# One block for a four-stage transformer and state-space kernel, with each stage's first operands made as the last stage ends

## The chip, the core and the metric

The kernel runs on one NeuronCore of a Trainium2 chip. Its time is the device time of the core in microseconds (us). Five engines work side by side and meet only through semaphores: TensorE (PE), VectorE (DVE), ScalarE (ACT), GpSimd (POOL) and SyncE (SP), which here does nothing but issue DMAs, wait, and clear semaphores.

## The reference

Four residual layers on 4 sequences of 512 tokens with 512 features, each on the layer norm of the tokens. All weights are float32.

```python
def reference(...):
    x = hidden_states                                   # (4, 512, 512)
    x = x + attention(_layernorm(x), Wq, bq, Wk, bk, Wv, bv, Wo, bo, five gates)
    x = x + ffn(_layernorm(x), gate_w, up_w, down_w, three scales)
    x = x + mixer(_layernorm(x), in_proj_w, gate_proj_w, out_proj_w, conv_w, ...)
    x = x + ffn(_layernorm(x), the same weights and scales)
    return x

def ffn(x):                                             # 512 -> 1536 -> 512
    y = silu(x @ fp8(gate_w) * gate_scale) * (x @ fp8(up_w) * up_scale)
    return y @ fp8(down_w) * down_scale

def mixer(h):                                           # 512 -> 1024 -> 512
    proj, gate = h @ in_proj_w.T, sigmoid(h @ gate_proj_w.T)
    X = silu(causal convolution of proj over 4 tokens)
    dt = softplus(per-head sum of X * dt_w + dt_b)
    s[l] = exp(-exp(A_log) * dt[l]) * s[l-1] + dt[l] * Bp * X[l]     # scan over tokens
    return ((Cp * s + Dp * X) * gate) @ out_proj_w.T

def attention(x):                                       # 16 heads of 32 features
    s = q @ k.T / sqrt(32)
    s = s - penalty(norm of k) + bonus(entropy of softmax(s)) + order bonus
          + gate * (mean(s) - s) * 0.1 - gate * mean|s[j+1] - s[j]| * 0.1
    return (softmax(s) @ v) @ Wo.T + bo
```

## The kernel before

The program is four calls one after another: `attention()`, `ffn("ffn1")`, `mixer()`, `ffn("ffn2")`. Tokens stay in SBUF in `XB`. Each call is a *phase* (lines 125 to 137): it takes its own semaphores and buffers, opens a block in which each engine has its own instruction list, and at the end of the block every engine meets the others in a barrier, four of them clear the phase's semaphores (line 135) and they meet once more (line 136). Inside a phase all order comes from semaphore waits that are written out by hand; there is no scheduler.

Precision: a float32 operand is split into a high part, rounded to the fp32r format, and a low part, the remainder. ScalarE makes the high part by a copy, VectorE (for tokens and hidden values) or GpSimd (for weights) makes the low part by a subtraction. A product with tokens is then two matmuls (`nH`, `nL`) or three in the mixer, where the weights are split too (`wH`, `wL`).

*Attention* ends with the last token parts of the output projection (`output`, line 436) on TensorE, which add up in PSUM, and a residual on VectorE (`finish`, line 821). In between, `layernorm_turn` (line 170) transposes the first sequence's normalised tokens into four PSUM banks for the next phase. During attention the FFN weights are rounded to fp8 values and stored in DRAM as `ffn_q`, 12 tiles of 768 KB, each with a gate, an up and a down part of 256 KB.

*FFN* (lines 1104 to 1316): for each sequence, for each of 12 tiles, `up` does 16 matmuls (8 for the gate half, 8 for the up half, line 1178) and `down` 8 (line 1193). ScalarE applies SiLU (line 1246), VectorE multiplies and splits (lines 1277 to 1285). At the phase's start SP loads all 12 weight tiles (lines 1148 and 1150), ScalarE and VectorE split the tokens of sequence 0 (`high`, line 1236; `low`, line 1256), and then `up` may begin. In the last sequence `turn` (line 1208) transposes the tokens for the mixer. `ffn1` loads the first mixer weights from DRAM after its own tiles (`load_next`).

*Mixer* (lines 1319 to 1829): 32 steps, 8 tiles of 128 channels for each of 4 sequences. A step's projection `project_both` is 12 matmuls for the input half and 12 for the gate half (lines 1408 to 1410). Weights come through two source slots: SP loads tile p (line 113), ScalarE makes its high part (`split_high`, line 1533), GpSimd its low part (`split_low`, line 1808). SP may load tile p when the low part of tile p-2 is made. At the phase's start ScalarE does `split_high(0)`, the token high parts (line 1539) and `split_high(1)`; VectorE clears `mix_sg` (line 1731), after which SP writes eight mask rows into it (line 1391) and only then loads tile 2. In step p ScalarE's list is: first tap of the convolution (line 1584), `split_high(p+2)`, tanh of the gate half (line 1622, semaphore `gated`), tanh for SiLU (line 1629). TensorE's gate half of tile p waits for `gated` of tile p-1, since both use one PSUM bank.

Of the kernel before, what the change touches and what calls it, by code (L numbers as in the profile page):

```python
# [26 lines left out]
P = 128  # L27
# [36 lines left out]
def hybrid_layers(nc, x, wq, wk, wv, wo, w_gate, w_up, w_down, w_in, w_mg, w_out, cols, rows,  # L64
                  identity, head_mask, group_mask, key_pos, out):
    ctx = ExitStack()
    with ctx:
# [27 lines left out]

        row_terms = sb("row_terms", [ROW_TERMS, SEQ], F32R)
# [10 lines left out]
        def mix_source(p):  # L107

            return wreg[:, 2 * KT * P * (p % 2):2 * KT * P * (p % 2 + 1)].rearrange("p (m n) -> p m n", m=2)

# [31 lines left out]
        LN_SEMS = ["x_stats", "moments", "rstd", "normed"]  # L142

# [20 lines left out]
        def layernorm_turn(pe, ph, to, ks=range(KT)):  # L164

            for k in ks:
                for t in range(TT):
                    if k == 0:
                        pe.wait_ge(ph["normed"], t + 1)
                    pe.transpose(bank[to[k]][:, t * P:(t + 1) * P], ph["N"][:, t, k * P:(k + 1) * P], ident[:, :])  # L170


        def attention():
# [65 lines left out]
            def prob_bank(m):  # L239
# [11 lines left out]
            sems += [f"x_in{b}" for b in range(BATCH)] + [f"w_in{j}" for j in range(3)] + [f"kept{j}" for j in range(3)]  # L251
            bufs = {"OT": ([P, 2, GROUPS, SEQ], F32), "qdk": ([P, 3, SEQ], F32), "k32": ([P, SEQ], F32),
                    "tmp": ([P, 6, SEQ], F32R), "Qs": ([P, 3, HG, SEQ], F32R),
                    "Ks": ([P, 3, HG, SEQ], F32R), "Ds": ([KSTK, 2, HG, SEQ], F32R), "E": ([P, 2, SEQ], F32),
# [5 lines left out]
            with phase("att", sems, bufs) as (ph, block):  # L260
# [52 lines left out]
                @block.sync  # L313
                def _(sp):
# [32 lines left out]
                    def reload(b):  # L347
# [3 lines left out]
                        sp.dma_start(XB[:, b], x[b].rearrange("(t p) n -> p t n", p=P)).then_inc(ph[f"x_in{b}"], 16)  # L351
# [58 lines left out]
                    for j in range(3):  # L410
                        sp.wait_ge(ph[f"kept{j}"], 16 * FT)

                @block.tensor
                def _(pe):
# [234 lines left out]
                @block.scalar  # L649
                def _(act):  # L650
# [46 lines left out]
                    for n in range(NS + LAG + 2):  # L697
# [49 lines left out]
                        if n == NS + 10:  # L747
                            layernorm_scalar(act, ph, load=False)

                @block.vector  # L750
                def _(dve):
# [191 lines left out]
                    for t in LAST:  # L943
                        finish(NO + t)

                @block.gpsimd
                def _(pool):
# [65 lines left out]
                    def residual(u):  # L1013
                        b, t = divmod(u, TT)
                        pool.wait_ge(ph[f"x_in{b}"], 16)
# [88 lines left out]
        def ffn(name, turned, load_next=None):  # L1104

            last = load_next is None
            sems = LN_SEMS + [f"w_in{i}" for i in range(FT)] + ["turn", "n_high", "n_low", "gate_mm", "up_mm", "silu", "hid", "h_high", "h_low",
                              "down", "down_end", "scaled", "sum_pool", "sum_dve", "next_w", "stored", "scale_in", "w_up0", "w_down0"]
            bufs = {"wf": ([P, FT, 3, 512], F32R), "N": ([P, TT, DM], F32), "nH": ([P, KT, SEQ], F32R),
                    "nL": ([P, KT, SEQ], F32R), "h32": ([P, 2, SEQ], F32),  # L1110
                    "hH": ([P, 3, SEQ], F32R), "hL": ([P, 3, SEQ], F32R),
                    "scale": ([P, 512], F32)}
            with phase(name, sems, bufs) as (ph, block):
# [25 lines left out]
                def turn_bank(b, k):  # L1139
                    return bank[turned[k] if b == 0 else k]  # L1140

# [3 lines left out]
                @block.sync  # L1145
# [740 lines left out]
```

## Time and profile before

| | |
|---|---|
| time, median of 3 runs (lowest, highest) | 1538.74 us (1538.58, 1542.55) |
| the profiled execution's own time | 1538.01 us |
| its span in the profile | 1535.7 us |
| TensorE busy | 1465.7 us, 95% |
| VectorE, ScalarE, GpSimd busy | 1054.6, 775.0, 491.4 us |
| mean granted TensorE clock | 0.981 of full |

The stages lie in the span as follows: attention to 657 us, the first FFN from 662 to 933, the mixer from 939 to 1256, the second FFN from 1261 to the end. The span is 2.3 us shorter than the execution's own time; that difference lies around the span.

A row of the timeline gives the start, the duration, the engine, the source line, the operation and its operands; in square brackets the time for which the engine sat idle before it and what released it. fp32r matmuls follow one another before the earlier one has left the array, so the distance of two starts is shorter than a duration.

### The profile page before, as it was taken

The numbers are of one execution on the slowest core, as the hardware profiler recorded it, in microseconds if no ns is written. First come the engines' busy times: TensorE is split into PE (matmuls) and PEld (weight loads), VectorE is DVE, ScalarE is ACT, GpSimd is POOL, SyncE is SP. The second block draws the span as 40 slices with busy tenths as digits, with TensorE's granted clock in tenths as the row PEclk, the third lists the DMA queues.
The fourth block names the chain that finished last, engine by engine and source line by source line (L and its number), as shares of the span: only waits on it lengthen the run. The fifth ranks groups of instructions, "written<-read, shape, count | busy, mean of one in ns | idle before, by whom it ended". The sixth has DMA issues, their size and how long they took to land. (4 is left out here: it accounts for less than half of the span.)

```text
span 1535.7 us, 20505 instructions
## 1 busy us (share of the span) xinstructions
PE 1465.7 (95%) x6816; PEld 1016.5 (66%) x6816; DVE 1054.6 (69%) x1993; ACT 775.0 (50%) x1675; POOL 491.4 (32%) x544
## 2 busy tenths in 40 slices
PE   6799999999999999989999998999999879999998
PEld 3455545555555554468888886777777758888886
DVE  6778888888888888344554546788888874545444
ACT  2678888788888878612122123655555632121210
POOL 4566667666664330200110104333323310101010
PEclk9789999999999999999999999999999989999999
DMA  9977776676666550071000001000000014000000
GB/s 288 118 130 115 115 129 104 104 136 109 108 109 115 67 68 10 29 273 63 1 1 1 0 1 55 28 1 1 1 0 1 1 65 189 28 1 28 1 28 28
DMA packets 64983, 101.70 MB, mean 66 GB/s; under 512 B 5588, under 2 KB 26844, under 8 KB 64880
## 3 DMA queue, kind: packets, MB, share of 16 engines
q1 hardware_dynamic: 64448, 99.62, 31.7%
q10 hardware_dynamic: 432, 0.79, 0.3%
q8 instruction: 55, 0.90, 0.3%
q14 instruction: 48, 0.39, 0.1%
HBM read 48.59 MB, written 13.63 MB: 41 GB/s over the span
## 5 line engine op out<-in xcount | busy, mean ns | idle before, releaser
L1178 PE MATMUL bank<-ffn_nH,ffn_wf 128*128 128x512 f32 x768 | 301.7, 393 | 10.2 <-DMA ffn_wf<-ffn_q 10.1
L1178 PE MATMUL bank<-ffn_nL,ffn_wf 128*128 128x512 f32 x768 | 301.2, 392 | 0.0
L1246 ACT ACTIVATE ffn_h<-bank,col 128x512 f32<-128x512 f32 x96 | 66.2, 690 | 402.7 <-PE bank L1178 402.7
L1277 DVE SCALAR_TENSOR_TENSOR ffn_h<-bank,col,ffn_h 128x512 f32<-128x512 f32 x96 | 72.1, 751 | 266.3 <-PE bank L1178 266.3
L1121 POOL TENSOR_TENSOR X<-X,ffn_N 128x512 f32<-128x512 f32 x28 | 35.5, 1300 | 558.4 <-DVE ffn_N L1267 558.4
L745 ACT ACTIVATE att_PT<-bank,coef 128x512 f32<-128x512 f32 x256 | 174.6, 685 | 64.3 <-PE bank L492 63.1
L899 DVE SCALAR_TENSOR_TENSOR att_E<-bank,att_nmax,att_E 128x512 f32<-128x512 f32 x256 | 189.7, 741 | 2.9 <-ACT att_E L703 2.4
L828 DVE TENSOR_REDUCE att_nmax<-bank 128x1 f32<-128x512 f32 x256 | 174.5, 682 | 12.3 <-PE bank L464 11.9
L703 ACT ACTIVATE att_E<-bank,att_nmax 128x512 f32<-128x512 f32 x256 | 175.4, 685 | 10.1 <-DVE att_nmax L828 10.0
L476 PE MATMUL bank<-att_Ds,att_Qs 96*128 96x512 f32 x256 | 170.5, 666 | 6.2 <-DVE att_Ab L894 3.3
L1178 PEld LDWEIGHTS bank<-ffn_nH,ffn_wf 128*128 128x128 f32 x768 | 145.6, 190 | 41.7 <-DMA ffn_wf<-ffn_q 11.3
L1178 PEld LDWEIGHTS bank<-ffn_nL,ffn_wf 128*128 128x128 f32 x768 | 145.7, 190 | 30.5
L1193 PE MATMUL bank<-ffn_wf,ffn_hH 128*128 128x512 f32 x384 | 150.1, 391 | 0.0
L1193 PE MATMUL bank<-ffn_wf,ffn_hL 128*128 128x512 f32 x384 | 149.5, 389 | 0.0
L417 PE MATMUL bank<-X,wreg 128*128 128x512 f32 x256 | 137.9, 630 | 0.8 <-ACT X L674 0.8
L516 PE MATMUL bank<-att_PT,wreg 128*32 128x512 f32 x512 | 134.7, 605 | 0.0
L522 PE MATMUL bank<-att_PT,ones 128*32 128x512 f32 x512 | 134.7, 605 | 0.0
L894 DVE TENSOR_REDUCE att_Ab<-bank 128x1 f32<-128x512 f32 x116 | 79.9, 689 | 72.8 <-PE bank L476 71.4
L464 PE MATMUL bank<-att_Ks,att_Qs 96*128 96x512 f32 x256 | 108.2, 424 | 12.1 <-DVE att_E L899 6.3
L1408 PE MATMUL bank<-mix_nH,mix_wH 128*128 128x512 f32 x256 | 102.2, 399 | 12.1 <-DVE mix_nL L1662 6.4
L716 ACT ACTIVATE bank<-bank 128x512 f32<-128x512 f32 x140 | 81.6, 583 | 47.7 <-PE bank L476 47.4
L492 PE MATMUL bank<-att_Qs,att_Ks 100*128 100x512 f32 x256 | 104.4, 412 | 0.3 <-DMA att_Qs<-att_rl 0.2
(178 smaller groups left out, 2860.5 us busy)
## 6 DMA issues: line engine op xcount, KB each, us to landing
ffn_wf<-ffn_q SPq DMA_DIRECT2D x22, 768.0 KB, 12.9
att_Ks<-att_tmp SPq DMA_DIRECT2D x48, 256.0 KB, 5.8
att_Ds<-att_tmp SPq DMA_DIRECT2D x48, 256.0 KB, 6.1
att_Qs<-att_tmp SPq DMA_DIRECT2D x45, 256.0 KB, 10.2
ffn_q<-wreg SPq DMA_DIRECT2D x36, 256.0 KB, 10.7
X<-x SPq DMA_DIRECT2D x8, 1024.0 KB, 5.5
out<-X SPq DMA_DIRECT2D x16, 256.0 KB, 2.0
wreg<-w_gate SPq DMA_DIRECT2D x12, 256.0 KB, 2.9
```

The lines of the kernel that those rows point to most:

```text
L417: mm = pe.matmul(at(f"{name}{G}")[:, :], att_w[:, "qk".index(name), k, features(G)], nT(G)[:, k, :], start=(k == 0), stop=(k == KT - 1))
L464: pe.matmul(score_bank(n)[:, :], ph["Qs"][0:KSTK, g % 3, h, t * P:(t + 1) * P], ph["Ks"][0:KSTK, g % 3, h, :], start=True, stop=True).then ...
L476: pe.matmul(bank[DIFF][:, :], ph["Qs"][0:KSTK, g % 3, h, t * P:(t + 1) * P], ph["Ds"][:, g % 2, h, :], start=True, stop=True).then_inc(ph[ ...
L492: pe.matmul(prob_bank(m)[:, :], ph["Ks"][0:KALL, gm % 3, h, k * P:(k + 1) * P], ph["Qs"][0:KALL, gm % 3, h, :], start=True, stop=True).the ...
L516: pe.matmul(to[HD * h:HD * (h + 1), :], V[:, gm % 2, k, HD * h:HD * (h + 1)], ph["PT"][:, (m + e) % NPT, :], start=(k == 0), stop=(k == TT ...
L522: last = pe.matmul(to[o:o + HD, :], ones32[:, :], ph["PT"][:, (m + e) % NPT, :], start=(k == 0), stop=(k == TT - 1), tile_position=(0, o))
L703: act.activation(ph["E"][:, n % 2, :], score_bank(n)[:, :], ACT.Exp, bias=ring("nmax", n), accum_out=ring("Z", n))\
L745: act.activation(ph["PT"][:, m % NPT, :], prob_bank(m)[:, :], ACT.Exp, scale=coef[:, C_A:C_A + 1]).then_inc(ph["prob"], 1)
L828: dve.tensor_reduce(ring("nmax", n), score_bank(n)[:, :], AX, ALU.max, negate=True)\
L899: dve.scalar_tensor_tensor(out=ph["E"][:, n % 2, :], in0=score_bank(n)[:, :], scalar=ring("nmax", n), in1=ph["E"][:, n % 2, :], op0=ALU.ad ...
L1178: mm = pe.matmul(bank[2 * j + i % 2][:, :], w[:, k, :], part[:, k, :], start=(k == 0 and part is ph["nH"]), stop=(k == KT - 1 and part is ...
L1193: mm = pe.matmul(bank[4 + t][:, :], part[:, (b * FT + i) % 3, t * P:(t + 1) * P], ph["wf"][:, i, 2, :], start=(i == 0 and part is ph["hH"] ...
```

## The change

Semaphores of all stages are taken once, and the whole program is one block. The barriers and the clearing at a stage's end are gone. Buffers that two stages share are now fixed ones: `ring_q` and `ring_k` (attention's `Qs` and `Ks`) and `halves` (attention's `tmp`). In them lie the FFN's split tokens, some of its weight tiles, and the mixer's split tokens and some of its weight tiles; `mix_tile` and `ffn_tile` say where. The FFN's tiles 0 and 1 are loaded in the stage before it, tiles 2 to 11 once the stage before has finished its residual. In place of the barriers stand waits on the earlier stage's semaphores.

```diff
         def phase(name, sems, buffers, tag=""):
             with ExitStack() as stack:
-                ph = {n: stack.enter_context(nc.semaphore(f"{name}_{n}{tag}")) for n in sems}
+                ph = dict(sems)
                 ph.update({n: sb(f"{name}_{n}{tag}", shape, dt, stack) for n, (shape, dt) in buffers.items()})
-                with nc.Block() as block:
-                    yield ph, block
-                for i, n in enumerate(sems):
-                    (nc.sync, nc.scalar, nc.vector, nc.gpsimd)[i % 4].sem_clear(ph[n])
-                nc.all_engine_barrier()
+                yield ph
...
+        def ffn_tile(first, i):
+            ring, w = first
+            if i < 2:
+                return halves[:, 3 * i:3 * i + 3]
+            if i < 8:
+                return w[:, i - 2]
+            return ring[:, :, :, :].rearrange("p a b n -> p (a b) n")[:, 3 * (i - 8):3 * (i - 8) + 3]
+
+        def load_first_tiles(sp):
+            for m, done in enumerate(("w_in0", "w_up0", "w_down0")):
+                sp.dma_start(halves[:, m].bitcast(F32), ffn_q[0][:, 512 * m:512 * (m + 1)]).then_inc(FFN[done], 16)
+            sp.dma_start(halves[:, 3:6].rearrange("p m n -> p (m n)").bitcast(F32), ffn_q[1]).then_inc(FFN["w_in1"], 16)
+
+        def ffn_high(act, ring, k, source):
+            act.wait_ge(FFN["turn0"], k + 1)
+            act.activation(tokens(ring)[0][:, k, :], source[:, :], ACT.Copy).then_inc(FFN["n_high"], 1)
+
+        def ffn_low(dve, ring, k, source):
+            dve.wait_ge(FFN["n_high"], k + 1)
+            dve.tensor_tensor(tokens(ring)[1][:, k, :], source[:, :], tokens(ring)[0][:, k, :].bitcast(F32),
+                              ALU.subtract).then_inc(FFN["n_low"], 1)
...
# attention, SP, after its last wait
+                    sp.wait_ge(ph["score"], NS)
+                    sp.wait_ge(ph["diff"], NS)
+                    load_first_tiles(sp)
# attention, TensorE's end
                     layernorm_turn(pe, ph, TURNED, (0, 1, 2))
-                    for t in LAST:
+                    for t in LAST[:2]:
                         output(NO + t, GROUPS - 1)
                     layernorm_turn(pe, ph, TURNED, (3,))
+                    for t in LAST[2:]:
+                        output(NO + t, GROUPS - 1)
# attention, ScalarE's end
+                    for k in range(KT):
+                        ffn_high(act, ring_q, k, bank[TURNED[k]])
# attention, VectorE's end
-                    for t in LAST:
+                    for k in range(3):
+                        ffn_low(dve, ring_q, k, bank[TURNED[k]])
+                    for t in LAST[:2]:
                         finish(NO + t)
+                    ffn_low(dve, ring_q, 3, bank[TURNED[3]])
+                    for t in LAST[2:]:
+                        finish(NO + t)
...
# FFN, SP
-                    for i in range(1, FT):
-                        sp.dma_start(ph["wf"][:, i].rearrange("p m n -> p (m n)").bitcast(F32), ffn_q[i]).then_inc(ph[f"w_in{i}"], 16)
+                    for done, n in left:
+                        sp.wait_ge(done, n)
+                    for i in range(2, FT):
+                        sp.dma_start(wf(i).rearrange("p m n -> p (m n)").bitcast(F32), ffn_q[i]).then_inc(ph[f"w_in{i}"], 16)
# FFN, TensorE, up and down
+                            if g == 0 and gate_free:
+                                pe.wait_ge(*(gate_free, up_free)[j])
...
+                            elif i == 0 and t == 0:
+                                pe.wait_ge(*down_free)
# FFN, ScalarE: for the mixer
+                    def mixer_high(p):
+                        act.wait_ge(ph["next_w"], 16 * 5)
+                        act.wait_ge(ph["up_mm"], (BATCH - 1) * FT + (2 if p == 0 else 10))
+                        for m in range(2):
+                            act.activation(mix_tile("H", m, p), mix_source(p)[:, m], ACT.Copy).then_inc(MIX["w_high"], 1)
...
+                            if b == BATCH - 1 and not last and i in (3, FT - 1):
+                                mixer_high((3, FT - 1).index(i))
+                    if not last:
+                        high(BATCH)
# FFN, VectorE
                     b = BATCH - 1
+                    if not last:
+                        low(BATCH)
                     for t in (0, 1):
                         scale_down(b, t)
# FFN, GpSimd
+                        if b == BATCH - 1 and not last:
+                            for p in range(2):
+                                mixer_low(p)
...
# mixer, SP
                     for p in range(2, MT):
                         sp.wait_ge(ph["w_low"], 2 * (p - 1))
+                        if p == MT - 1:
+                            for done, n in (("in_mm", 2), ("w_high", 2 * 5), ("convd", 3)):
+                                sp.wait_ge(ph[done], n)
+                            for done in FFN.values():
+                                sp.sem_clear(done)
                         load_mix_source(sp, p, ph[f"src{p % 2}"])
+                    for done in ATT.values():
+                        sp.sem_clear(done)
+                    for done in ("in_mm", "gate_mm"):
+                        sp.wait_ge(ph[done], NT - MT + 3)
+                    load_first_tiles(sp)
# mixer, TensorE
+                        elif p == 1:
+                            pe.wait_ge(FFN["scaled"], BATCH * TT)
# mixer, ScalarE's start and end
-                    split_high(0)
-                    tokens_high(0)
-                    split_high(1)
+                    act.wait_ge(FFN["down_end"], BATCH * TT)
                     out_high(0)
...
+                    for k in range(KT):
+                        ffn_high(act, ring_k, k, bank[k])
# mixer, VectorE's start and end
                     dve.memset(ph["sg"][:, :], 0.0).then_inc(ph["zeros"], 1)
-                    tokens_low(0)
...
+                    for k in range(KT):
+                        ffn_low(dve, ring_k, k, bank[k])
                     finish(BATCH - 1)
...
-        attention()
-        ffn("ffn1", turned=TURNED, load_next=load_mix_weights)
-        mixer()
-        ffn("ffn2", turned=range(KT))
+        with nc.Block() as whole:
+            attention()
+            ffn("ffn1", ring_q, ring_k, left=((ATT["x_out"], NO + TT), (FFN["n_low"], KT)), down_free=(FFN["n_low"], KT),
+                gate_free=(ATT["x_out"], NO + 2), up_free=(ATT["x_out"], NO + TT), load_next=load_mix_weights)
+            mixer()
+            ffn("ffn2", ring_k, ring_q, left=((MIX["x_out"], BATCH * TT), (FFN["n_low"], KT)),
+                down_free=(MIX["x_out"], BATCH * TT))
```

Three places show how instructions have moved. First, VectorE from the end of attention into the first FFN, before (`X` is the residual, `ffn_nL` the tokens' low part, ISA is the clearing of one semaphore, `ffn_h` the FFN's hidden values):

```order
L821 TENSOR_TENSOR X<-bank,X 128x512 [waits att_xb,att_filled] x4
L132 UNCONDITIONAL_BRANCH
L135 ISA [waits barrier_Pool_Activation_PE_DVE_SP_release]
L135 ISA x19
L1251 UNCONDITIONAL_BRANCH [waits barrier_Pool_Activation_PE_DVE_SP_release]
L1256 TENSOR_TENSOR ffn_nL<-bank,ffn_nH 128x512 [waits ffn1_n_high] x4
L1277 SCALAR_TENSOR_TENSOR ffn_h<-bank,col,ffn_h 128x512 [waits ffn1_silu,ffn1_up_mm]
```

The same place after the change:

```order
L197 TENSOR_TENSOR ring_q<-bank,ring_q 128x512 [waits ffn_n_high] x3
L886 TENSOR_TENSOR X<-bank,X 128x512 [waits att_xb,att_filled] x2
L197 TENSOR_TENSOR ring_q<-bank,ring_q 128x512 [waits ffn_n_high]
L886 TENSOR_TENSOR X<-bank,X 128x512 [waits att_xb,att_filled] x2
L1344 UNCONDITIONAL_BRANCH
L1373 SCALAR_TENSOR_TENSOR ffn_h<-bank,col,ffn_h 128x512 [waits ffn_silu,ffn_up_mm]
```

The 20 clears and the two barrier waits are gone, and the low parts stand among the residuals instead of behind the barrier. Second, ScalarE from the last SiLU of the first FFN into the mixer, before (`mix_wH` is a weight tile's high part, `mix_nH` the tokens', `mix_src0` the loaded tile 2):

```order
L1246 ACTIVATE ffn_h<-bank,col 128x512 [waits ffn1_h_low,ffn1_gate_mm] x3
L132 UNCONDITIONAL_BRANCH
L135 ISA [waits barrier_Pool_Activation_PE_DVE_SP_release]
L135 ISA x8
L1527 UNCONDITIONAL_BRANCH [waits barrier_Pool_Activation_PE_DVE_SP_release]
L1533 ACTIVATE mix_wH<-wreg 128x512 x2
L1539 ACTIVATE mix_nH<-bank 128x512 x4
L1533 ACTIVATE mix_wH<-wreg 128x512 x2
L1546 ACTIVATE mix_oH<-wreg 128x512
L1584 ACTIVATE wreg<-bank,col 128x512 [waits mix_in_mm]
L1533 ACTIVATE mix_wH<-wreg 128x512 [waits mix_src0]
L1622 ACTIVATE wreg<-bank 128x512 [waits mix_gate_mm]
```

And after (tile 1's high part is now in `ring_k`, the tokens' in `ring_q`, tile 2's in `halves`):

```order
L1335 ACTIVATE ffn_h<-bank,col 128x512 [waits ffn_h_low,ffn_gate_mm] x3
L1325 ACTIVATE ring_k<-wreg 128x512 [waits ffn_up_mm,ffn_next_w]
L1317 ACTIVATE ring_q<-bank 128x512 [waits ffn_turn] x4
L1644 UNCONDITIONAL_BRANCH
L1665 ACTIVATE mix_oH<-wreg 128x512 [waits ffn_down_end]
L1703 ACTIVATE wreg<-bank,col 128x512 [waits mix_in_mm]
L1652 ACTIVATE halves<-wreg 128x512 [waits mix_src0]
L1739 ACTIVATE wreg<-bank 128x512 [waits mix_gate_mm]
```

Tile 1 and the tokens have moved ahead of the stage's boundary (tile 0 stands four tiles earlier still); the split of tile 2 still stands between the first tap and the gate's tanh. Third, SP from the loads for the mixer onward, after the change (`wreg` takes the mixer's weights, `mix_sg` the mask rows):

```order
L1488 UNCONDITIONAL_BRANCH [waits ffn_next_w]
L1494 DMA mix_sg<-head_mask 1x128 [waits mix_zeros]
L132 DMA wreg<-w_in 128x4x128 [waits mix_w_low]
L132 DMA wreg<-w_mg 128x4x128
L1503 ISA [waits mix_w_high,mix_convd,mix_in_mm,mix_w_low]
L1503 ISA x35
L1506 ISA x77
L188 DMA halves<-ffn_q 128x512 [waits mix_gate_mm,mix_in_mm]
```

Before, this list had the same loads without the ISA rows between them, and 9 ISA rows and a barrier ahead of the mask rows; now 36 clears stand before the load of tile 7 and 77 behind it, and the second FFN's first tiles follow.

## Rows read from the trace of the kernel before

**Rows 1.** Busy time by stretch: us, busy of each engine, granted clock, DMA share, GB/s

```profile
662.00:933.00 271.00, 270.94 (x1216) 224.66 (x1216) 130.49 (x221) 51.98 (x77) 16.47 (x13) 0.99 0.12 46
```

**Rows 2.** The chain of waits in the second FFN: start, us, what

```profile
1259.62 6.80 DMA ffn_wf<-ffn_q
...
1272.21 3.63 PE bank L1178 x16
```

**Rows 3.** Timeline of PE, attention into the first FFN

```profile
655.84 0.60 PE L170 MATMUL bank<-ident,wreg 128*128 128x128 f32 x4
661.81 0.79 PE L1178 MATMUL bank<-ffn_nH,ffn_wf 128*128 128x512 f32 x1 [5.37 <-DMA ffn_wf<-ffn_q]
...
667.73 0.40 PE L1178 MATMUL bank<-ffn_nH,ffn_wf 128*128 128x512 f32 x1
```

**Rows 4.** The same place, DVE and ACT

```profile
651.55 0.69 DVE L890 TENSOR_TENSOR att_OT<-bank,wreg 64x512 f32<-64x512 f32 x1 [9.14 <-ACT wreg L739]
656.04 0.69 DVE L821 TENSOR_TENSOR X<-bank,X 128x512 f32<-128x512 f32 x1 [0.17 <-PE bank L436]
...
659.02 2.06 ACT L1236 ACTIVATE ffn_nH<-bank 128x512 fp32r<-128x512 f32 x4 [7.57 <-PEq L136]
```

**Rows 5.** Timeline of PE, the first FFN into the mixer

```profile
932.55 0.39 PE L1193 MATMUL bank<-ffn_wf,ffn_hL 128*128 128x512 f32 x1
939.34 0.77 PE L1408 MATMUL bank<-mix_nH,mix_wH 128*128 128x512 f32 x1 [6.40 <-DVE mix_nL L1662]
...
949.76 0.39 PE L1408 MATMUL bank<-mix_nH,mix_wH 128*128 128x512 f32 x1
```

**Rows 6.** The same place, DVE, POOL, SP's queue and ACT

```profile
934.10 1.26 DVE L1121 TENSOR_TENSOR X<-X,ffn_N 128x512 f32<-128x512 f32 x1
937.00 0.48 DVE L1731 MEMSET mix_sg<- 128x512 f32 x1 [1.64 <-PEq L136]
...
937.54 2.50 POOL L1808 TENSOR_TENSOR mix_wL<-wreg,mix_wH 128x512 fp32r<-128x512 f32 x2 [2.73 <-ACT mix_wH L1533]
...
937.51 2.32 SPq L1391 DMA_DIRECT2D mix_sg<-head_mask  x8
940.07 0.39 SPq L113 DMA_DIRECT2D wreg<-w_in  x1
940.50 0.51 SPq L113 DMA_DIRECT2D wreg<-w_mg  x1
...
945.17 1.14 ACT L1533 ACTIVATE mix_wH<-wreg 128x512 fp32r<-128x512 f32 x2
947.24 0.60 ACT L1622 ACTIVATE wreg<-bank 128x512 f32<-128x512 f32 x1 [0.93 <-PE bank L1410]
```

**Rows 7.** DMA issues from 940.0 to 941.2 us: count, size, us to landing

```profile
wreg<-w_mg SPq DMA_DIRECT2D x1, 256.0 KB, 3.3
```

**Rows 8.** Timeline of PE late in the mixer: a wait and what follows

```profile
1227.76 0.80 PE L1448 MATMUL bank<-mix_oH,mix_cbH 128*128 128x512 f32 x1 [3.31 <-POOL mix_cbL L1824]
...
1230.80 0.39 PE L1448 MATMUL bank<-mix_oL,mix_cbH 128*128 128x512 f32 x1
```

**Rows 9.** Timeline, the mixer into the second FFN: PE, then ACT and DVE

```profile
1255.75 0.39 PE L1448 MATMUL bank<-mix_nH,mix_cbL 128*128 128x512 f32 x1
1260.88 0.50 PE L1178 MATMUL bank<-ffn_nH,ffn_wf 128*128 128x512 f32 x1 [4.75 <-DMA ffn_wf<-ffn_q]
...
1264.86 0.39 PE L1178 MATMUL bank<-ffn_nH,ffn_wf 128*128 128x512 f32 x1
...
1251.22 0.63 ACT L1591 ACTIVATE mix_cbH<-mix_st 128x512 fp32r<-128x512 f32 x1 [3.41 <-DVE mix_st L1698]
...
1254.11 2.75 DVE L1728 TENSOR_TENSOR X<-bank,X 128x512 f32<-128x512 f32 x4 [1.53 <-PE bank L1448]
```

**Rows 10.** SP's load of tile 7 and ACT's first use of it

```profile
965.21 0.51 SPq L113 DMA_DIRECT2D wreg<-w_mg  x1
...
976.54 1.16 ACT L1533 ACTIVATE mix_wH<-wreg 128x512 fp32r<-128x512 f32 x2
```

More of the change, by code:

```diff
@@ L141, in hybrid_layers, with semaphores @@
         TURNED = (3, 4, 6, 5)
         LN_SEMS = ["x_stats", "moments", "rstd", "normed"]
+        def semaphores(name, names):
+            return {n: ctx.enter_context(nc.semaphore(f"{name}_{n}")) for n in names}
+        FFN = semaphores("ffn", LN_SEMS + [f"w_in{i}" for i in range(FT)] + [
+            "turn0", "turn", "n_high", "n_low", "gate_mm", "up_mm", "silu", "hid", "h_high", "h_low", "down", "down_end",
+            "scaled", "sum_pool", "sum_dve", "next_w", "stored", "scale_in", "w_up0", "w_down0"])
@@ L259, in attention @@
                     "rh": ([GT, P], F32R), "rl": ([GT, P], F32R)}
-            with phase("att", sems, bufs) as (ph, block):
+            ATT.update(semaphores("att", sems))
+            with phase("att", ATT, bufs) as ph:
+                ph["tmp"], ph["Qs"], ph["Ks"] = halves, ring_q, ring_k
                 OT = ph["OT"]
@@ L1101, in _, with ffn, hL, wf @@
                         residual(NO + t)
-        def ffn(name, turned, load_next=None):
+        def ffn(name, ring, others, left, down_free, gate_free=None, up_free=None, load_next=None):
             last = load_next is None
[L1107 to L1113, printed above, removed]
+            bufs = {"N": ([P, TT, DM], F32), "wf": ([P, 6, 3, 512], F32R), "h32": ([P, 2, SEQ], F32),
+                    "hL": ([P, 2, SEQ], F32R), "scale": ([P, 512], F32)}
+            with phase(name, FFN, bufs) as ph:
+                ph["nH"], ph["nL"] = tokens(ring)
+                ph["hH"] = ring[:, 0, 0:3]
+                def hL(q):
+                    return ph["hL"][:, q] if q < 2 else ring[:, 0, 3]
+                def wf(i):
+                    return ffn_tile((others, ph["wf"]), i)
                 y = ph["N"]
@@ L1154, in _ @@
                     if last:
+                        for done in ("down", "silu", "hid", "sum_pool"):
+                            sp.wait_ge(ph[done], 1)
+                        for done in MIX.values():
+                            sp.sem_clear(done)
                         for b in range(BATCH):
@@ L1655, in _ @@
                     product_high(DRAIN + 3)
-                @block.vector
+                    act.wait_ge(FFN["w_in0"], 16)
+                    for k in range(KT):
+                        ffn_high(act, ring_k, k, bank[k])
+                @whole.vector
                 def _(dve):
@@ L1829, in _ @@
                         out_low(o)
-        attention()
-        ffn("ffn1", turned=TURNED, load_next=load_mix_weights)
-        mixer()
-        ffn("ffn2", turned=range(KT))
+                    pool.wait_ge(FFN["w_in0"], 16)
+        ATT = {}
+        NO = (BATCH - 1) * TT
+        with nc.Block() as whole:
[5 more added lines that the diff above has]
+                down_free=(MIX["x_out"], BATCH * TT))
+        for i, done in enumerate(FFN.values()):
+            (nc.sync, nc.scalar, nc.vector, nc.gpsimd)[i % 4].sem_clear(done)
+        nc.all_engine_barrier()
 def kernel(**inputs):
```

142 lines of the change are left out of this document (84 added, 58 removed).

## The prediction

> **What bounds the kernel now.** I read the page first (TensorE is busy 95% of the span), then busy time by stretch, then the timeline engine by engine at the three places where one stage ends and the next begins. Inside a stage TensorE is the bound: in the first FFN it is busy 270.94 of 271 us [rows 1], 16 matmuls of `up` take 3.63 us, so one follows another every 0.227 us [rows 2], and a weight tile's `up` and `down`, 24 matmuls, take 5.44 us. What it loses, it loses at the stage ends, where it waits for what stands behind the barrier. [...]
>
> I count an idle stretch from start to start, less the 0.227 us that one matmul needs, and the slow clock as the time of n starts less n times 0.227.
>
> - Attention to FFN: the last transposes start at 655.84 and are issued by 656.3; the next matmul is at 661.81: 5.5 us idle. Its 15th starts at 667.73, so 14 took 5.92 us against 3.18: 2.7 us [rows 3].
> - FFN to mixer: 932.55 to 939.34: 6.6 us idle. Then 12 slow ones; the gate half of tile 1, the 37th, starts at 949.76 in place of 939.34 + 36 x 0.227 = 947.5: 2.2 us [rows 5].
> - Mixer to FFN: 1255.75 to 1260.88: 4.9 us idle. The 11th starts at 1264.86, 10 took 3.98 against 2.27: 1.7 us [rows 9]. Tile 1 then lands 6.80 us after its issue at 1259.62, 0.2 us late for TensorE [rows 2].
>
> Together 17.0 us idle, 6.6 us of slow clock and 0.2 us: 23.8 us, 1.5% of the time. That is all that the change can reach.
>
> **Attention to FFN.** Token high and low parts move ahead of the end. ScalarE is free from 651.5 and needs about 0.5 us for each high part (2.06 us for four) [rows 4]. VectorE finishes `att_OT` at 652.24 [rows 4] and then has three low parts (0.62 us each), two residuals (0.69), one low part, two residuals: 4 x 0.62 + 4 x 0.69 = 5.2 us, done at about 657.5. Before, it was done at 656.73 [rows 4]. TensorE's own list has the same work, so it is at `up` at 656.3, with the first three low parts made at 654.2 and the fourth at about 656.2. The up half starts 8 matmuls later, at 658.1; it waits for all four residuals (657.5). I price that at nothing; if VectorE is 1 us later than I count, 0.4 us of it shows. Tiles 0 and 1 are loaded some 20 us earlier. Tiles 2 to 11 are issued at about 657.6. Tile 2 is needed after 40 matmuls, at 665.4; the slowest landing that I have for 768 KB, 6.80 us with another tile ahead of it [rows 2], gives 664.4. After that a tile is needed each 5.44 us. So the idle 5.5 us goes, and with it what brought the clock down: **8.2 us**, bounds 5.5 (the clock falls all the same) and 8.3.
>
> **FFN to mixer.** Here a stall goes and another comes. TensorE can start at 932.78: tiles 0 and 1 are split earlier in ScalarE's and GpSimd's idle time, the tokens' low parts are made by about 931, ahead of VectorE's scaling, which they delay by some 0.5 us (I have no row for the order of the two; bounds 0 and the whole 2.5 us of four low parts). Tile 0's both halves and tile 1's input half are 36 matmuls, 8.2 us, to 940.95. The gate half of tile 1 needs `gated`, the tanh of tile 0's gate, and in ScalarE's list the split of tile 2 stands before it. Tile 2 comes by a chain that moves little:
>
> - VectorE's last residual ended at 935.36 [rows 6], now about 935.9; the clearing of `mix_sg`, 0.48 us, ends at 936.35 in place of 937.48;
> - SP's eight mask rows, 2.32 us, to 938.7. Before, SP then waited for GpSimd (low parts done at 940.04) and issued at 940.07 [rows 6]; that wait is gone;
> - both halves of tile 2 landed at 940.50 + 3.3 = 943.8, 3.73 us behind the first issue [rows 6, 7]; now 942.45;
> - split 1.14 us and tanh 0.60 us [rows 6], then TensorE: 944.3.
>
> So TensorE waits 3.35 us in its new place. The gate half of tile 1 starts 949.76 - 944.3 = 5.4 us earlier than before, where the best case was 8.8. A wait of 3.31 us in the mixer was followed by the slow clock: six starts 0.43 us apart, 7 starts in 3.04 us against 1.59, 1.45 us lost [rows 8]. The three places above lost 1.7 to 2.7. I take 2.0 us, which leaves **3.4 us**; bounds 0.7 (VectorE 2 us later and the slow clock at 2.7) and 5.4 (clock stays up).
>
> [...]
>
> Later steps keep what the gate half of tile 1 has gained: tile 3 is issued behind tile 2, and each further tile waits for GpSimd's split of the tile two before.
>
> SP's list has 36 clears before tile 7's load and 77 behind it. From VectorE's end at 656.73 to ScalarE's first instruction at 659.02 passed 2.3 us with 20 clears and two barriers [rows 4], so a clear is at most 0.11 us and 36 are at most 4.1. Tile 7 was issued by 965.72 and landed 3.3 us later, at 969.0; it was first used at 976.54 [rows 7, 10]: 7.5 us of cover. Nothing waits for SP behind the 77 until the second FFN.
>
> **Mixer to FFN.** ScalarE's last high part ends at 1251.85 [rows 9], the token high parts follow to 1254.2 and the low parts to about 1255.2. TensorE has its last product issued at 1255.98 and goes on at once. The residuals, 2.75 us from 1254.11 before [rows 9], now run from 1255.2 to 1258.0; they free the banks that `down` needs at 1263, and start the loads of tiles 2 and on: needed at 1265.1, landed by 1258.1 + 6.8 = 1264.9 at worst. Gain 4.9 + 1.7 + 0.2 = **6.8 us**, bounds 4.9 and 6.9.
>
> The branches into the next stage's code remain. The trace has none by itself; a barrier with 9 clears, the branch and all took 1.64 us on VectorE [rows 6], so one costs between nothing and 1.6 us. As it stands ahead of matmuls still queued, I take nothing. [...]
>
> **The sum.** 8.2 + 3.4 + 6.8 = 18.4 us. The profiled execution took 1538.0 us, so 1519.6; it lay 0.7 us under the median of the runs, 1538.7, against which it is **1520.3 us**, 1.2% less.
>
> **The rivals.**
>
> 1. *The new stall leaves the clock up.* For it: it is about as long as the shortest wait that brought it down, and the two differ in what TensorE did around them. Against: that one did [rows 8], and so did 4.75, 5.37 and 6.40 us. FFN to mixer then gives 5.4 us, in all 20.4: 1518.3 us.
> 2. *FFN to mixer gives next to nothing.* The chain to tile 2 is only 1.4 us earlier by my count; if VectorE's four low parts delay it by their full 2.5 us, or the branches take their 1.6 us on VectorE and SP, what is left there is 0.7 to 1 us. In all 15.9: 1522.8 us. For it: the chain hangs on one VectorE instruction. Against: VectorE waits for TensorE before its scaling, which covers most of the low parts.
> 3. *The clock falls although there is no idle stretch*, or a branch holds TensorE for 1.6 us at each place: the idle time alone is won in two places and 0.7 to 3.4 in the third, 5.5 + 4.9 + 1.5 = 11.9 us: 1526.8 us. Against: at full supply the trace shows the full clock throughout [rows 1].
> 4. *Slower.* The 36 clears cost far more in SP's running list than behind a barrier. From 7.5 / 36 = 0.21 us for one, tile 7 comes late and TensorE waits; from (7.5 + 18.4) / 36 = 0.72 us the whole gain is gone, and at 1 us a clear the time is 1538.7 - 18.4 + 28.5 = 1548.8 us. Against: the bound of 0.11 us.
>
> **How the numbers follow.** Forecast 0.48, rival 1 0.17, rival 2 0.19, rival 3 0.12, rival 4 0.02, and 0.02 that the operands stand ready but the stage ends keep their length by something that I do not see, with no change. This kernel's measurement tells about 0.3%, 4.6 us, from no change; all cases but the last two (0.04) lie beyond it, though rival 3 could lose some more: faster 0.95, same 0.03, slower 0.02. The range from 1516.5 us (rival 1 and 1.8 us for places counted short) to 1526 us holds the forecast, rivals 1 and 2, and part of rival 3: 0.85.
>
> **What will show it.** In the profile after: at both FFN starts `up` follows within 0.3 us of the earlier stage's last instruction and at 0.227 us a matmul. In the mixer a wait of about 3.3 us ahead of the gate half of tile 1, put down to ScalarE, then some ten matmuls at 0.427 us. The first gate tanh on ScalarE directly behind the split of tile 2. No wait for weights at tiles 2 and 7. I am wrong if the stall is absent or above 5 us, if `up` starts slow, or if the rest of a stage takes longer than before by more than 1 us.

## The result and the profile after

| | before | changed |
|---|---|---|
| median of the comparison's runs (lowest, highest) | 1540.64 us (1538.58, 1542.65) | 1521.7 us (1519.32, 1524.8) |
| profiled execution, its span | 1538.01 us, 1535.7 us | 1520.05 us, 1518.2 us |
| ratio of changed to before, 95% interval | | 0.9875 (0.9857 to 0.9893) |

The change makes the kernel 1.25% faster. The page of the changed kernel, the lines that answer to those of before:

```profile
span 1518.2 us, 20453 instructions
PE 1461.9 (96%) x6816; PEld 1016.0 (67%) x6816; DVE 1057.8 (70%) x1993; ACT 774.7 (51%) x1675; POOL 491.3 (32%) x544
...
PE 82%; DVE 8%; DMA 4%; ACT 2%; issue 1%; SPq 1%; POOL 0%; ACTq 0%; DVEq 0%
```

The work is the same, 6816 matmuls and as much busy time. The third line is the chain that ended last. It can now be followed through the whole program, 82% of it on TensorE; before, it was cut at the last barrier and covered only the second FFN.

TensorE at the three places, changed kernel. First attention into the FFN, with VectorE and ScalarE (timeline rows: start, duration, engine, line; in brackets idle time and releaser):

```profile
652.76 1.98 PE L497 MATMUL bank<-wreg,att_OT 128*128 128x512 f32 x4 [0.64 <-DVE att_OT L955]
...
656.34 6.05 PE L1259 MATMUL bank<-ring_q,halves 128*128 128x512 f32 x24
...
652.74 1.89 DVE L197 TENSOR_TENSOR ring_q<-bank,ring_q 128x512 fp32r<-128x512 f32 x3
...
655.85 0.69 DVE L197 TENSOR_TENSOR ring_q<-bank,ring_q 128x512 fp32r<-128x512 f32 x1
656.46 1.28 DVE L886 TENSOR_TENSOR X<-bank,X 128x512 f32<-128x512 f32 x2
...
651.94 1.57 ACT L193 ACTIVATE ring_q<-bank 128x512 fp32r<-128x512 f32 x3
```

`up` (L1259) has no bracket: it follows the last output product at once, and 24 matmuls take 6.05 us. The first two starts, 656.34 and 656.97, stand 0.63 us apart, with the last output product (start 656.31, 0.43 us behind the one before it, and 0.59 us long) still under way; the others follow 0.23 us apart. In [rows 3] there were 5.37 us of idle time and 0.427 us a matmul. High and low parts stand where the prediction had them. Then the FFN into the mixer:

```profile
932.90 0.39 PE L1524 MATMUL bank<-ring_q,ring_k 128*128 128x512 f32 x1
937.38 0.50 PE L1522 MATMUL bank<-ring_q,ring_k 128*128 128x512 f32 x1 [4.09 <-ACT wreg L1739]
...
941.83 0.39 PE L1522 MATMUL bank<-ring_q,halves 128*128 128x512 f32 x1
...
927.14 1.29 DVE L1198 TENSOR_TENSOR X<-X,ffn_N 128x512 f32<-128x512 f32 x1
928.49 0.48 DVE L1851 MEMSET mix_sg<- 128x512 f32 x1
...
929.00 2.65 SPq L1494 DMA_DIRECT2D mix_sg<-head_mask  x8
931.70 0.39 SPq L132 DMA_DIRECT2D wreg<-w_in  x1
...
935.69 1.15 ACT L1652 ACTIVATE halves<-wreg 128x512 fp32r<-128x512 f32 x2 [7.03 <-DMA wreg<-w_mg]
936.75 0.58 ACT L1739 ACTIVATE wreg<-bank 128x512 f32<-128x512 f32 x1
```

The reader is to follow the wait of 4.09 us backwards. TensorE waits for the tanh of tile 0's gate (L1739). ScalarE did it directly behind the split of tile 2 (L1652), for which it had idled 7.03 us, waiting for the DMA. SP issued that load at 931.70, behind eight mask rows, which had waited for the clearing of `mix_sg`, which stands behind the last residual (L1198). This is the new stall, at the place and by the chain of the prediction. The 13th matmul behind it starts at 941.83: 12 took 4.45 us against 2.72, so 1.7 us went to the slow clock: the granted clock is 0.50 of full from 938.0 to 941.0 us, and matmuls start 0.43 us apart there in place of 0.23. Last, the mixer into the second FFN:

```profile
1240.98 1.91 PE L226 MATMUL bank<-ident,wreg 128*128 128x128 f32 x16
...
1245.27 0.39 PE L1562 MATMUL bank<-ring_q,mix_cbL 128*128 128x512 f32 x1
1245.49 7.42 PE L1259 MATMUL bank<-ring_k,halves 128*128 128x512 f32 x32
...
1242.37 2.48 DVE L197 TENSOR_TENSOR ring_k<-bank,ring_k 128x512 fp32r<-128x512 f32 x4 [0.27 <-ACT ring_k L193]
1244.77 2.48 DVE L1848 TENSOR_TENSOR X<-bank,X 128x512 f32<-128x512 f32 x4
```

32 matmuls in 7.42 us with nothing ahead of them, where [rows 9] had 4.75 us of idle time and ten slow ones.

**A ruler for all runs.** Executions with the same attention instructions differ by up to 6 us in attention (last section), more than some edits are worth. So I cut each profiled execution at three waits that all kernels have: attention's last wait (PE for `att_OT`), the mixer's wait at tile 5 (1.5 us, for ScalarE), and the wait of some 4.2 us in the mixer's last steps. *Start* is the time of the first, A, B and C are the stretches between them and to the span's end.

| kernel | start | A | B | C |
|---|---|---|---|---|
| before | 652.3 | 322.6 | 265.6 | 295.2 |
| changed | 652.8 | 311.6 | 265.7 | 288.2 |
| changed again, e1 | 652.4 | 311.4 | 265.7 | 288.2 |
| tiles 2, 3 first, e2 | 658.3 | 305.6 | 265.7 | 288.2 |
| tiles 2, 3 behind the clear, e3 | 654.8 | 308.9 | 266.3 | 288.3 |
| mixer starts late, e4 | 654.7 | 311.9 | 265.7 | 288.2 |
| weights late, e5 | 657.1 | 318.3 | 265.7 | 296.5 |
| tokens late, e6 | 653.2 | 317.0 | 266.3 | 292.6 |
| all clears ahead of tile 7, e7 | 652.8 | 311.5 | 265.7 | 288.3 |
| e2 and e4 together, e8 | 654.3 | 311.9 | 265.7 | 288.2 |
| e2 again, e9 | 657.8 | 305.5 | 265.7 | 288.4 |

Edits that don't touch a stretch leave it alone within 0.2 us, but for two B of 266.3. A holds the first two places, C the third. The change took 11.1 us from A and 7.0 from C. A divides where TensorE is done with the FFN's last product. Before, that was 280.5 us behind attention's last wait (932.55 + 0.23 - 652.30); now it is 272.2, and the mixer's first matmul starts there (924.97 - 652.76). So 8.3 us belong to the first place, and the other 2.8 to the second.

### The profile page after: what moved, and what is told of

It is laid out like the page before. It is cut to its first block, busy times and chain, and to the rows that moved or that the text cites. A ratio compares the mean times of both kernels' runs of the same rounds, so it can differ in the third digit from the quotient of the medians.

```text
span 1518.2 us, 20453 instructions
## 1 busy us (share of the span) xinstructions
PE 1461.9 (96%) x6816; PEld 1016.0 (67%) x6816; DVE 1057.8 (70%) x1993; ACT 774.7 (51%) x1675; POOL 491.3 (32%) x544
## 4 chain that ended last, share of the span: by engine, by line
PE 82%; DVE 8%; DMA 4%; ACT 2%; issue 1%; SPq 1%; POOL 0%; ACTq 0%; DVEq 0%
PE bank L1259 23%; PE bank L1275 11%; PE bank L577 7%; PE bank L1562 5%; PE bank L478 5%; PE bank L487 4%; PE bank L497 4%; PE bank L525 3%; PE bank L537 3%; PE bank L553 3%; PE bank L1522 3%; PE bank L1524 3%; PE bank L1523 3%; DVE att_E L964 2%; DMA ring_q<-halves 2%
## 5 line engine op out<-in xcount | busy, mean ns | idle before, releaser
L1198 POOL TENSOR_TENSOR X<-X,ffn_N 128x512 f32<-128x512 f32 x28 | 35.5, 1294 | 487.8 <-DVE ffn_N L1364 487.8
L537 PE MATMUL bank<-att_Ds,ring_q 96*128 96x512 f32 x256 | 170.4, 666 | 6.2 <-DVE att_Ab L959 3.4
L525 PE MATMUL bank<-ring_k,ring_q 96*128 96x512 f32 x256 | 108.0, 424 | 9.0 <-DVE att_E L964 5.1
L553 PE MATMUL bank<-ring_q,ring_k 100*128 100x512 f32 x256 | 104.0, 410 | 0.4 <-DMA ring_q<-att_rl 0.3
L1946 POOL TENSOR_TENSOR mix_cbL<-mix_st,mix_cbH 128x512 fp32r<-128x512 f32 x27 | 45.3, 1677 | 167.4 <-ACT mix_cbH L1710 167.4
L537 PEld LDWEIGHTS bank<-att_Ds,ring_q 96*128 96x128 f32 x256 | 49.7, 194 | 72.5 <-issue 50.6
L1829 DVE SCALAR_TENSOR_TENSOR wreg<-bank,col,wreg 128x511 f32<-128x511 f32 (+2 forms) x96 | 71.8, 748 | 27.9 <-ACT wreg L1703 25.6
L1259 PE MATMUL bank<-ring_q,ffn_wf 128*128 128x512 f32 x384 | 90.9, 389 | 0.0
L1259 PE MATMUL bank<-ring_k,ffn_wf 128*128 128x512 f32 x384 | 90.9, 389 | 0.0
L1095 POOL TENSOR_SCALAR wreg<-wreg 128x512 f32<-128x512 f32 x36 | 69.2, 1921 | 52.0 <-DVE wreg L902 51.5
L478 PEld LDWEIGHTS bank<-X,wreg 128*128 128x128 f32 x256 | 45.1, 192 | 55.4 <-issue 50.6
```

What stands on the lines that cost most here:

```text
L478: mm = pe.matmul(at(f"{name}{G}")[:, :], att_w[:, "qk".index(name), k, features(G)], nT(G)[:, k, :], start=(k == 0), stop=(k == KT - 1))
L525: pe.matmul(score_bank(n)[:, :], ph["Qs"][0:KSTK, g % 3, h, t * P:(t + 1) * P], ph["Ks"][0:KSTK, g % 3, h, :], start=True, stop=True).then ...
L537: pe.matmul(bank[DIFF][:, :], ph["Qs"][0:KSTK, g % 3, h, t * P:(t + 1) * P], ph["Ds"][:, g % 2, h, :], start=True, stop=True).then_inc(ph[ ...
L553: pe.matmul(prob_bank(m)[:, :], ph["Ks"][0:KALL, gm % 3, h, k * P:(k + 1) * P], ph["Qs"][0:KALL, gm % 3, h, :], start=True, stop=True).the ...
L1259: mm = pe.matmul(bank[2 * j + i % 2][:, :], w[:, k, :], part[:, k, :], start=(k == 0 and part is ph["nH"]), stop=(k == KT - 1 and part is ...
```

## The experiments

**e1: the changed kernel again,** beside e2, e3 and e4.

> The changed kernel once more, timed beside the others on one chip. All theories: 1520 to 1522 us, 18 us below the kernel before.

Measured 1519.77 us (1519.55 to 1525.74), ratio 0.9876 (0.9859 to 0.9893); its stretches agree with the first profile within 0.1 us. The median lies 0.2 us below the range expected.

**e2: load tiles 2 and 3 first.** SP's list in the mixer:

```diff
+                    for p in (2, 3):
+                        sp.wait_ge(ph["w_low"], 2 * (p - 1))
+                        load_mix_source(sp, p, ph[f"src{p % 2}"])
                     sp.wait_ge(ph["zeros"], 1)
...
-                    for p in range(2, MT):
+                    for p in range(4, MT):
```

> SP loads the mixer's weight tiles 2 and 3 ahead of its wait for the cleared buffer and of the eight mask rows; nothing else changes. Theory (the split of tile 2 on ScalarE, which waits for that load, holds back the first gate tanh and with it TensorE): the loads go out some 10 us earlier, the wait of 4.09 us ahead of tile 1's gate half goes to below 0.5 us, and the 1.7 us of slow clock behind it too: 5.5 to 6.2 us less than the changed kernel, about 1514.5 us. Rival (the next thing is late by as much, the mask rows, the first taps of the convolution on VectorE and the SiLU tanh behind them): the wait moves by one or two tiles and the gain is 0 to 2 us.

Measured 1516.58 us (1515.28 to 1519.57), ratio to before 0.9849 (0.9836 to 0.9863). SP's queue, ScalarE and VectorE in e2:

```profile
925.59 0.37 SPq L132 DMA_DIRECT2D wreg<-w_in  x1
...
934.15 1.14 ACT L1655 ACTIVATE halves<-wreg 128x512 fp32r<-128x512 f32 x2
936.19 0.60 ACT L1742 ACTIVATE wreg<-bank 128x512 f32<-128x512 f32 x1 [0.90 <-PE bank L1527]
940.56 0.63 ACT L1749 ACTIVATE mix_sg<-wreg 128x512 f32<-128x512 f32 x1 [3.77 <-DVE wreg L1832]
...
937.87 0.43 DVE L1856 CAST mix_pick<-mix_sg 128x512 fp32r<-128x512 f32 x1 [3.31 <-DMA mix_sg<-head_mask]
```

The first load leaves 9.0 us ahead of the mask rows (925.59 against 934.59). The split of tile 2 waits for nothing, the tanh now waits for TensorE and not the other way round, and TensorE has no wait here at all and a granted clock of 1.00 (924 to 937 us). A is 6.0 us shorter, the 4.25 us of idle time and the 1.7 us of slow clock. So the stall and its cause are shown. The rival is seen in the last two rows: the mask rows do hold back the first taps and the SiLU tanh by 3.8 us, but TensorE arrives later than that. The medians give less, 3.2 us beside e1; see e9.

**e3: the same loads behind the clearing, ahead of the mask rows.**

```diff
                     sp.wait_ge(ph["zeros"], 1)
+                    for p in (2, 3):
+                        sp.wait_ge(ph["w_low"], 2 * (p - 1))
+                        load_mix_source(sp, p, ph[f"src{p % 2}"])
                     for g in range(HG):
```

> The same loads behind the wait for the cleared buffer, but ahead of the mask rows, so 2.65 us earlier than in the changed kernel. [...] If a wait of 1.5 us still brings the clock down: 2.7 us less. Rival (mask rows, now 1.8 us later, become the bound through the first taps): less than 1 us gained.

Measured 1519.53 us (1518.11 to 1520.12), ratio 0.9864 (0.9851 to 0.9878); A is 2.6 us shorter than in the changed kernel. TensorE and VectorE in e3:

```profile
936.87 0.50 PE L1525 MATMUL bank<-ring_q,ring_k 128*128 128x512 f32 x1 [1.52 <-ACT wreg L1742]
940.96 0.50 PE L1525 MATMUL bank<-ring_q,halves 128*128 128x512 f32 x1 [1.03 <-DVE wreg L1832]
...
937.55 1.13 DVE L1856 CAST mix_pick<-mix_sg 128x512 fp32r<-128x512 f32 x1 [6.51 <-DMA mix_sg<-head_mask]
```

Theory and rival each have a part. The wait is 1.5 us and the granted clock stayed at 1.00 (934 to 944 us), but the mask rows hold VectorE back: its first instruction that uses them starts 282.8 us behind attention's last wait, 2.9 us later than in the changed kernel, the first taps stand behind it, and a second wait of 1.0 us follows. The theory had a wait of some 1.5 us, 4.09 less 2.65, and 4.4 us in all if the clock stays up; 2.6 came in A. The whole shows less: B is 0.6 us longer, for a reason that stays open, and the median is only 0.2 us below e1's, with an attention that was 2.3 us longer than e1's in the profiled execution.

**e4: TensorE starts the mixer when the last residual is done.**

```diff
+                        if p == 0:
+                            pe.wait_ge(FFN["sum_dve"], 2)
                         project(p, 0, in_bank(p), ph["in_mm"])
```

> TensorE's first projection of the mixer waits until VectorE has finished the last residual of the FFN, as a barrier without its clears would have it; everything else is made early as before. It starts some 3.5 us later. Theory (tile 2's chain sets the time in this place, not TensorE's start): most of the 3.5 us comes out of the 4.09 us wait, so the time is the same within 1 us; if the two short waits leave the clock up it is up to 1.7 us less. Rival (each us that TensorE starts earlier is won): 3.5 us more, 1524 us.

Measured 1522.25 us (1519.65 to 1525.81), ratio 0.9885 (0.987 to 0.99). A is 311.9 us, against 311.6 and 311.4 in the two profiles of the changed kernel.

```profile
930.34 0.79 PE L1522 MATMUL bank<-ring_q,halves 128*128 128x512 f32 x1 [3.32 <-DVE X L1198]
930.93 0.63 PE L1523 MATMUL bank<-ring_q,halves 128*128 128x512 f32 x1
```

TensorE starts the mixer 3.5 us later (275.7 us behind attention's last wait in place of 272.2) and at the slow clock (granted 0.50 from 930 to 936 us), which costs another 2.9 us: its 51st matmul starts 14.2 us behind the first, where in e2, at the full clock throughout, it is 11.3. Yet it costs 0.3 to 0.5 us in all, since no wait ahead of tile 1's gate half is left: the stall of 4.25 us and its 1.7 us of slow clock are gone. As the change stands, the early start into the mixer is worth next to nothing; it is waited away. The median is 2.5 us above e1's and would not have told this from the rival's 3.5; attention was 2.2 us longer than e1's in the profiled execution.

**e8: e2 and e4 together.**

> Tiles 2 and 3 loaded ahead (as in e2) and TensorE's start of the mixer held until VectorE's last residual (as in e4). Theory: without the wait for tile 2 there is nothing left to hide the late start, so it costs its 3.3 us and the slow clock behind it, 1.5 to 2.7 us: 5 to 6 us more than e2 over the stretch from attention's last wait to the wait at the mixer's tile 5, where in e4 it cost 0.3 us. Rival (e4's late start was cheap for another reason, such as slack later in the mixer): 0 to 1 us more than e2.

Measured 1523.07 us (1521.95 to 1524.63), ratio 0.9882 (0.9866 to 0.9898). A is 311.9, 6.4 us more than in e2. The same late start costs 0.3 to 0.5 us where the load of tile 2 holds TensorE back and 6.4 us where it doesn't: 3.5 us of start and 2.9 us of slow clock. That is 0.4 us above the range expected, since the slow clock took more than the 2.7 us allowed for. It settles that e4's late start was hidden by that stall and by nothing later.

**e9: e2 again.**

> e2 once more, for its time on a second occasion. From e2's trace, stretch by stretch 5.9 us less than the changed kernel, so 1514 us in an execution whose attention is as short as the changed kernel's; the medians move with the length of attention, which differed by up to 6 us between executions of the same instructions. Rival (the medians are right and the gain is only 3 us): the stretch from attention's last wait to the wait at the mixer's tile 5 is over 308 us instead of 305.6.

Measured 1517.84 us (1515.47 to 1519.09), ratio 0.9843 (0.9828 to 0.9859). A is 305.5 again, so the gain of 6 us in its stretch is there twice, and the rival is out. The medians of the whole kernel show 2 to 5 us of it; attention took longer in both profiled executions (last section). This is the fastest version found: 1.5 to 1.6% below the kernel before.

**e5: the first weights as late as without loading ahead.**

```diff
+                            if g == 0:
+                                pe.wait_ge(ph["w_in2"], 16)
```

> Both FFNs' first matmul waits in addition for weight tile 2, whose load is issued only when the stage before has finished its residual; everything else, tokens and barriers, as in the changed kernel. So the first weights come as late as if none were loaded ahead. Theory (idle time and the slow clock it brings, both per place): issue at 657.8 and 1247.3 us of the changed kernel, landing 4 to 5 us later, so TensorE is idle some 6 us at each place and 1.7 to 2.7 us of slow clock follow: 15 to 18 us more in all, the whole gain of the two places is gone. Rival (the barrier with its clears was the cost, the operands only a part): less than 8 us more.

Measured 1539.49 us (1537.49 to 1543.67), ratio 1.0005 (0.9995 to 1.0014). TensorE idles at both FFN starts:

```profile
666.45 8.90 PE L1261 MATMUL bank<-ring_q,halves 128*128 128x512 f32 x32 [5.23 <-issue]
...
1262.95 9.30 PE L1261 MATMUL bank<-ring_k,halves 128*128 128x512 f32 x32 [6.02 <-issue]
```

The profile names no releaser here ("issue"); the added wait is for tile 2, issued at 662.08 and landed 4.3 us later. A grows by 6.8 us and C by 8.3, in all 15.1 of the 15.3 us that the two FFN starts had gained (8.3 and 7.0). 32 matmuls need 8.90 and 9.30 us where 7.42 was seen above: the granted clock is 0.50 up to 669 and up to 1266 us. So without a barrier, but with late weights, the gain at the two FFN starts is gone, and the rival is out. That the median loses 18 us and not 15 goes with an attention that was over 4 us longer in the profiled execution.

It isn't shown that the removal of the barrier by itself is worth nothing. SP's first load stands 5.0 us behind attention's last wait in e5 and stood 6.7 behind it before (659.01 - 652.30); at the third place, behind the mixer's last 4.2 us wait, it is 17.4 against 17.8 us. But e5's first matmul waits for a whole tile of 768 KB, which took 4.3 us, where the kernel before waited for the first 256 KB, which took some 3.0. So up to 1.7 and 0.4 us may be the barrier's own; the rest of the two places is weights and tokens that stand ready.

**e6: tokens split behind the last residual.** ScalarE waits for all residuals, VectorE does them first, at both FFN starts:

```diff
+                    act.wait_ge(ph["x_out"], NO + TT)
                     for k in range(KT):
                         ffn_high(act, ring_q, k, bank[TURNED[k]])
...
-                    for k in range(3):
-                        ffn_low(dve, ring_q, k, bank[TURNED[k]])
-                    for t in LAST[:2]:
-                        finish(NO + t)
-                    ffn_low(dve, ring_q, 3, bank[TURNED[3]])
-                    for t in LAST[2:]:
+                    for t in LAST:
                         finish(NO + t)
+                    for k in range(KT):
+                        ffn_low(dve, ring_q, k, bank[TURNED[k]])
```

> The FFNs' first tokens are split only when VectorE has finished all residuals of the stage before, on ScalarE and VectorE; weights are still loaded ahead and there is no barrier. [...]

Measured 1529.57 us (1529.35 to 1530.89), ratio 0.9937 (0.992 to 0.9953). A grows by 5.5 and C by 4.4 us, 9.9 in all. Of A's 5.5 us only 4.4 lie ahead of the mixer (its first matmul stands 276.6 us behind attention's last wait, against 272.2); the other 1.1 came behind the mixer's stall, which the edit doesn't touch and where the clock stayed down longer (40.4 us from that matmul to the wait at tile 5, against 39.3). So the edit costs 8.8 us. I had put 5 us on it if waits of 2 us leave the clock up, and 8 to 10 if they bring it down; my theory falls on the clock. TensorE's first wait in e6, and its clock around there (stretch, busy times of PE, PEld, DVE, ACT, POOL, granted clock, DMA share, GB/s):

```profile
659.55 9.47 PE L1257 MATMUL bank<-ring_q,halves 128*128 128x512 f32 x32 [2.23 <-DVE ring_q L197]
```

```profile
660.00:661.00 1.00, 1.00 (x6) 0.59 (x4) 1.00 (x2) 0.98 (x2) 0.00 (x0) 1.00 0.00 0
661.00:662.00 1.00, 1.00 (x4) 0.66 (x3) 0.19 (x1) 0.45 (x1) 0.00 (x0) 0.62 0.00 0
662.00:663.00 1.00, 1.00 (x4) 0.81 (x3) 0.00 (x0) 0.49 (x1) 0.00 (x0) 0.50 0.79 172
```

The wait of 2.23 us was long enough, though the clock fell only when TensorE had been at work again for over 1 us. So the tokens' early making is worth 4.4 us at each place even with the weights there: `up` starts 2.4 us later, and its 32 matmuls take 2.0 us more for the pace of the low parts and the slow clock.

**e7: all clears ahead of tile 7.** The list of cleared semaphores in front of that load becomes `(*FFN.values(), *ATT.values())`.

> All 113 semaphore clears of the mixer stand ahead of the load of weight tile 7, in place of 36. In the changed kernel 36 clears took 2.1 us (from GpSimd's low part at 954.1 us to the issue at 956.25), 0.058 us each, so tile 7 is issued some 4.5 us later, at 960.8, and lands at about 964.2, ahead of its use at 965.9. Theory: no wait for it, time as the changed kernel. Rival (a clear costs more in a running list than that stretch tells): tile 7 comes late and its split on ScalarE waits for the DMA.

Measured 1521.76 us (1519.98 to 1525.15), ratio 0.9889 (0.9872 to 0.9905); no stretch moved.

```profile
961.13 0.37 SPq L132 DMA_DIRECT2D wreg<-w_in  x1
...
965.34 0.68 ACT L1692 ACTIVATE mix_dec<-bank,negA 128x512 f32<-128x512 f32 x1
965.91 1.16 ACT L1650 ACTIVATE ring_q<-wreg 128x512 fp32r<-128x512 f32 x2
```

The load leaves 7.0 us behind GpSimd's low part at 954.1, 113 clears at 0.062 us, and ScalarE's split still waits for nothing. Both figures include SP's waits ahead of the clears; from their difference, 77 clears in 4.9 us, one takes 0.063 us. The rival with slow clears is out.

## Why the prediction came out as it did

Predicted 1520.3 us, with a range of 1516.5 to 1526, and 18.4 us of gain. Measured were 1521.7 us and, from the medians, 18.9 us of gain. Between the two profiled executions the gain is 18.0 us, 17.5 in the span and 0.5 around it. The three places gave 18.1 us. That the sum is so close is in part luck: the second place came out 0.6 us short and the other two 0.3 us over, and 0.6 us that attention and stretch B were longer are made up by 0.5 us around the span, none of them forecast.

- *Attention to FFN*, predicted 8.2, measured 8.3. The order of parts and residuals, the start without a wait and the full clock all show in the rows. The cover of VectorE's last two residuals held: they are done at 657.7 and the up half starts at 658.6, 0.9 us later, where I had 0.6.
- *FFN to mixer*, predicted 3.4, measured 2.8. The mechanism was right, as e2 shows; the terms of the sum were off, and in part against one another. The stall is 4.25 us, start to start less one matmul, against 3.35. VectorE's last residual ended 3.46 us behind TensorE's last product of the FFN, against 2.58 before: the four low parts pushed it by 0.9 us where I had put 0.5 without a row. The mask rows took 2.65 us in place of 2.32, and tile 2 landed 3.99 us behind its issue, not 3.73. The last two I had taken unchanged from before; this time tile 3's load was issued right behind. Together that is some 1.0 us, and the stall is 0.9 us longer. The slow clock took 1.7 where I had 2.0, which gave back 0.3.
- *Where the clock fell.* Both profiles of the changed kernel show the slow clock (granted 0.50) behind the stall, but in the first the clock fell 0.4 us behind the restart at 937.38, and in e1 0.1 us ahead of the one at 937.00. Behind the same stall it took 1.7 us here and 2.8 in e6, where it was already at 0.50 when TensorE restarted at 942.22.
- *Mixer to FFN*, predicted 6.8, measured 7.0.
- *The branches*, priced at nothing: TensorE has no idle time at any of the three boundaries; the next stage's first matmul starts 0.03, 0.23 and 0.22 us behind the last one.
- *The clears*, bounded by 0.11 us each: 36 took at most 2.1 us, 0.058 each.
- *Rivals.* The clock did fall (rival 1 out), the second place kept 2.8 us (rival 2 had 0.7 to 1), no slow clock at the FFN starts (rival 3 out), tile 7 never late (rival 4 out, e7).
- *What I had not asked.* I took a wait of 3.3 us as the shortest that brought the clock down; in e6 one of 2.2 us did. A lateness of that size at an FFN start costs about twice the wait, 4.4 us.

## What to carry to other kernels

At a stage's end look for each operand of the next stage's first instruction, and for the *second* tile as well: the first were ready here, and the wait moved to the first thing that still came through the old chain (clear, small DMAs, load) and stood ahead of a small operation in an in-order list. Put loads that depend on little ahead of small DMAs that wait for something; here three moved lines were worth 6 us in their stretch. And count an idle stretch of TensorE with its slow matmuls behind it: between 1.5 and 2.9 us came on top at the places read here where it idled over 2 us.

## What the runs showed of the hardware

- TensorE's clock: in the stages read here, every wait of 2.23 us and more was followed by a granted clock of 0.50 of full; behind those of 1.52 and 1.03 us in e3 it stayed at 1.00. The length of one wait does not settle it: near 580 us in attention the same two waits stand in all the changed kernels, of 0.7 us and, 2 us later, of 1.1 to 1.4; the clock fell behind them to about 0.50 in e2, e3, e5 and e9 (second wait 1.35 to 1.38 us) and stayed at 1.00 in the other six profiles (1.14 to 1.35 us). The fall can come after TensorE has resumed: in e6 over 1 us later. The same start behind the same wait can cost different amounts: 1.7 us behind the changed kernel's stall, 2.8 in e6.
- Attention, whose instructions are the same in all the changed kernels, ended its last wait between 652.4 and 658.3 us in ten profiled executions. At SP's first load of `att_rh`, between 90.6 and 94.1 us, the start already differs by over 3 us, and in e2, e3, e5 and e9 the slow stretch of the clock near 585 us comes on top. The two profiles of e2's kernel had 658.3 and 657.8. If the rest is taken as constant, its nine executions had 654.0 to 658.3 and never the 652 to 653 that seven of the twelve executions of the changed kernel and e7 had. Whether that is chance or something in how the program lies in memory stays open; no run was made for it. It is why I take the gain of e2 from its stretch, 6 us, and not from the medians, 2 to 5.
- A semaphore clear in SP's list took 0.058 to 0.063 us.
